# Group mean between the second and third distance of a vertical blur, in a two-layer depthwise convolution kernel

## The chip, the cores and the metric

One NeuronCore of one Trainium2 chip. The metric is device time in microseconds of one execution; lower is better. Kernel before: 13753.86 us, the median of three runs (13744.25 to 13754.44).

## The reference, cut to what matters

`x` has 16 images of 64 channels of 256 x 256 floats. Two layers follow each other.

```python
# layer 0: x1 = x + depthwise 7x7 (reflect padding) of the group-normalized x,
# with one 7x7 kernel for each image and channel
pooled  = mean(gn(x), axis=(2, 3))
weights = sigmoid(gelu(pooled @ w1 + b1) @ w2 + b2)        # 7x7 for each (image, channel)
x1 = x + conv7x7(reflect_pad(gn(x)), weights)
# layer 1: y = gn(x1), 32 groups of two channels each
y = (x1 - mean(x1 of the group)) / sqrt(var(x1 of the group) + eps)
gx, gy = sobel_x(y), sobel_y(y)
edge = mean over channels of (gx**2 + gy**2)               # one map for each image
sigma = 0.6 + 0.6 * (edge - min) / (max + 1e-6)
g = normalized exp(-offset**2 / (2 * sigma**2)), offsets -3 to 3, for each pixel
out = x1's y + blur of y along the rows with g, then along the columns with g
```

Two things matter for what follows. The mean and variance of a group of two channels are needed before y exists. The blur of an image needs its whole edge map, so it can only start when all 64 channels have been convolved.

## The kernel before, in words

**Stages.** The kernel works on one image at a time, in pairs of channels (u = 0 and 1), 32 pairs to an image; a pair is a group of the normalization. While the channels of image k are convolved, those of image k-1 are blurred. `batches` unrolls this into 17 stages: a first one with the convolution alone (`front`), 15 with both (`front` and `back`), and a last one with the blur alone. In each, `pairs` runs a body for a first pair, a loop of 30 and a last pair (`behind` is false in the first, `ahead` in the last). Between the stages stand the work on the edge map, the seam between the two halves of an image, and the tables of taps.

**How the order is set.** Every engine has its own instruction stream, written out by hand, and waits on counting semaphores. An engine runs its stream strictly in the order written. What the change touches are positions in three of these streams.

**TensorE** (`body` at L746). For a pair n: `convolve(n, 0)` (21 matmuls L701, two for the halo L706), `sobel` of channel 0 of the pair before (L688, ten matmuls), `convolve(n, 1)`, `vertical(b)`, `group_mean(n)`, `sobel` of channel 1 of the pair before, `vertical(b + 1)`. `vertical` makes three vertical differences (distances 1 to 3) of a horizontally blurred channel of the image before; for each it runs two groups of three matmuls (L676, L677, L678) into one bank pair of `ps_blur`. `group_mean` (L742) is two narrow matmuls, which the trace shows as four, that sum over the partitions the sums and sums of squares of the two channels just convolved; it waits for `summed`, that is for the second channel's sum of squares. Its result shares the PSUM tile `ps_edge` with the gradients, so the `sobel` behind it waits until the moments have been copied out.

**ScalarE** (L590). In the order of a pair: copy of the centre (L530), sum of x1 (L543), `round_blurred(b)` (L535), square of the gradients (L585), sum of squares (L550), sum of the other channel, `round_x` (L558), sum of squares of the other channel (L550, with its accumulator read), `round_blurred(b + 1)` (L535), `move_moments` (L564), `round_x`, `round_y` twice (L571), `square`, `keep_y` twice (L580). `round_blurred(b + 1)` writes the one buffer that the three matmul groups of `vertical(b)` read, and waits for all of them:

```python
act.wait_ge(hblur, HSTEPS * (b + 1))
need(act, vblur_mm, 3 * b)
nc.scalar.activation(b_parts[:, 0], ps_b, ACT.Copy).then_inc(b_high, 1)
```

`keep_y` releases the PSUM bank into which the next pair's convolution of the same channel goes.

**VectorE** (L914). Per pair, around the change: `weigh(b, 1)`, `add_pairs`, `gather(b, .., 1)`, `weigh(b, 2)`, `gather(b, .., 2)` (L844 and L854), `split_blurred(b + 1)` (L833), `moments_chain` (L879 minus_var, L882 y_shift, L886, L889 var_eps, all one or two columns wide), `weigh(b, 3)` (L844), `gather(b, .., 3)` (L857), `scale_shift` (L893, y_bias), `split_y` (L898). `scale_shift` needs y_rstd, which GpSimd computes from var_eps (L451). L898 is what `keep_y` waits for.

**GpSimd** (L468). Per pair: sums of shifted rows (L424) and their weighing (L428) for channel 1, padding of x (L442), two pair sums for the next pair's channel 0, `split_x` (L446) for the next x, `weigh_sums(b + 2, 1)` (L428), `group_rstd` (L451, waits for var_eps), `weigh_sums(b + 2, 2)` (L428), `pair_sums(b + 2, .., 3)` (L424), `weigh_sums(b + 2, 3)`, `split_x`, and the two scales. All of its operands are in SBUF.

**SyncE** (L369) issues all DMAs, in one queue: the next x, the store of a finished channel, the stream of x for the next image's statistics, and for each channel of the next pair the taps (L272, 896 KB), the taps beyond the seam (L277), the send of the halo rows to DRAM (`send_halo`, four DMAs, L292, which waits for GpSimd's `split_x`) and their fetch in another layout (`fetch_halo`, two DMAs, L305, which waits at L297 until the sent rows have landed).

Of the kernel before, what the change touches and what calls it, by code (L numbers as in the profile page):

```python
# [28 lines left out]
PAD = K // 2  # L29
# [19 lines left out]
def build(nc, x, w2_laid, mlp_laid, bands, out):  # L49
# [10 lines left out]
    with ExitStack() as ctx:  # L60
# [122 lines left out]
        def alone(wait, engine):  # L183


            wait.then_inc(held[engine], 1)
# [53 lines left out]
        def _(sp):  # L240
# [121 lines left out]
            def batch(k, front, back, stream):  # L362
                if stream:
                    if front and (not isinstance(k, int) or k > 0):
                        alone(sp.wait_ge(seam_low, k), "sp")
                    for j in range(2):
                        load_stream(C + C * k + j, k + 1, j, j)

                def body(n, i, behind, ahead):  # L369
                    if front and ahead:  # L370
                        load_x(n + 1, k, i + 1, 0)
                    if back and behind:
                        store(n - 1 - PAIRS, k - 1, i - 1, 1)
                    if front and ahead:
                        load_x(n + 1, k, i + 1, 1)
                    if stream and ahead:
                        load_stream(2 * n + C + 2, k + 1, i * 2 + 2, 0)
                    if front and ahead:
                        load_taps(n + 1, i * 2 + 2, 0)
                        load_beyond_taps(n + 1, i * 2 + 2, 0)  # L380
                    if stream and ahead:
                        load_stream(2 * n + C + 3, k + 1, i * 2 + 3, 1)
                    if front and ahead:
                        load_taps(n + 1, i * 2 + 3, 1)
                        load_beyond_taps(n + 1, i * 2 + 3, 1)
                        send_halo(n + 1, 0)
                    if back:
                        store(n - PAIRS, k - 1, i, 0)
                    if front and ahead:
                        fetch_halo(n + 1, 0)  # L390
                        send_halo(n + 1, 1)
                        fetch_halo(n + 1, 1)
                pairs(sp, k, body)

                def last_store():
                    if back:
                        store((k - 1) * PAIRS + (PAIRS - 1), k - 1, PAIRS - 1, 1)
                if front:
                    if stream:
                        alone(sp.wait_ge(streamed, C * (k + 2)), "sp")  # L400
                    for h in range(2):
                        gather_seam(k, h)
                if stream:
                    enter(k + 1, last_store)
                else:
                    last_store()
# [264 lines left out]
        def _(pe):  # L671
# [35 lines left out]
                                            start=False, stop=(t == 1))  # L707
                last.then_inc(conv_done, 1)

            def vertical(b):  # L710
                pe.wait_ge(b_low, b + 1)
                for d in range(PAD):
                    pe.wait_ge(gathered, PAD * b + d + 1)
                    banded(ps_blur[:, d], BLUR + d, (b_parts[:, 0], b_parts[:, 1])).then_inc(vblur_mm, 1)

# [29 lines left out]
            def batch(k, front, back, stream):  # L745
                def body(n, i, behind, ahead):  # L746
                    m, b = 2 * n, 2 * n - C
                    if front:
                        convolve(n, 0)
                        if behind:  # L750
                            sobel(m - 2, 0, n)
                        convolve(n, 1)
                    if back:
                        vertical(b)
                    if front and behind and not back:
                        sobel(m - 1, 1, n)
                    if front:
                        group_mean(n, behind, back)
                    if front and behind and back:
                        sobel(m - 1, 1, n + 1)  # L760
                    if back:
                        vertical(b + 1)
                pairs(pe, k, body)
                m = (k + 1) * C - 2
                if stream:
                    x_means(k + 1)
                if front:
                    sobel(m, 0, (k + 1) * PAIRS)
                if stream:
                    x_variances(k + 1)  # L770
                if front:
                    sobel(m + 1, 1, (k + 1) * PAIRS)
                    seam_gradients(k)
                if stream:
                    mlp(k + 1)
                if front:
                    seam_sums(k)
# [40 lines left out]
        def _(dve):  # L818
# [90 lines left out]
            def batch(k, front, back, stream):  # L909
# [4 lines left out]
                def body(n, i, behind, ahead):  # L914
                    m, b = 2 * n, 2 * n - C
# [16 lines left out]
                    if back:  # L932
# [3 lines left out]
                        gather(b, i, 0, 1)  # L936
                        weigh(b, 2)
                        gather(b, i, 0, 2)
                        split_blurred(b + 1)
                    if front:  # L940
                        moments_chain(n, i)
                    if back:
                        weigh(b, 3)
                        gather(b, i, 0, 3)
                    if front:
# [266 lines left out]
```

## Time and profile before

| | |
|---|---|
| median of three runs | 13753.86 us |
| the profiled execution's own time | 13766.94 us |
| its span (first to last instruction) | 13764.8 us |
| mean granted TensorE clock | 0.936 of full speed |
| busy share PE / DVE / POOL / ACT | 84% / 85% / 66% / 43% |
| mean busy share of the 16 DMA engines | 60.5% |

The profile is one execution. PE is TensorE's matmuls, PEld its weight loads, DVE VectorE, ACT ScalarE, POOL GpSimd, and SPq the queue of SyncE. A row of a timeline gives the start in us from the start of the span, the duration, the engine, the source line, the operation, output and inputs by the names in the program, how many instructions were merged ("x4"), and in brackets the idle time ahead and what ended it. Starts of an engine's instructions follow each other closer than their durations say, since they are pipelined: a wide VectorE instruction is shown as 0.68 us and the next starts 0.60 us behind it. Of L428 a page row says 1291 ns in the mean, of L893 628 ns as median with 218 as the least and 1241 as the most.

### The profile page before, as it was taken

To read this page: it belongs to the slowest core of one execution; us is meant where nothing else is said; L and a number is where in the kernel's file an instruction comes from. 1 tells how busy PE (TensorE), PEld (TensorE's weight loads), DVE (VectorE), ACT (ScalarE), POOL (GpSimd) and SP (SyncE) were. 2 spreads that over 40 slices of the span, in tenths; PEclk is the share of its full clock that TensorE was granted. 3 is DMA by queue.
4 is the path that set the end of the run, shared out by engine and by line. 5 is a ranking of instruction groups with operands and counts; after the bars stand their busy time and mean duration, and the time that the engine had idled before them with its cause. 6 is when DMAs were issued, how large, how long until landed. Compare 5 with 4: busy or idle time off the path is not lost. (4 is left out here: it accounts for less than half of the span.)

```text
span 13764.8 us, 261615 instructions
## 1 busy us (share of the span) xinstructions
PE 11583.2 (84%) x55136; PEld 9545.2 (69%) x55136; DVE 11644.5 (85%) x18775; ACT 5882.2 (43%) x10913; POOL 9025.3 (66%) x9767
## 2 busy tenths in 40 slices
PE   4779889797997979799797988979799797979955
PEld 3657767676776767677676776767677676767744
DVE  3249889797997979899797988979799797979978
ACT  2334444343443434444343444444344443444411
POOL 1127667576776757577575766767577675757766
PEclk8889999898998989999898999989899898989976
DMA  6556566566666666566666656666566666665600
GB/s 185 164 152 184 164 190 186 162 186 169 181 179 171 185 166 186 165 186 185 165 186 167 185 154 193 185 170 185 163 184 176 177 183 166 185 168 158 162 29 29
DMA packets 3172525, 2311.13 MB, mean 168 GB/s; under 512 B 136784, under 2 KB 2911952, under 8 KB 3172304
## 3 DMA queue, kind: packets, MB, share of 16 engines
q1 hardware_dynamic: 3172432, 2310.29, 60.5%
q14 instruction: 84, 0.69, 0.0%
q8 instruction: 9, 0.15, 0.0%
HBM read 2010.04 MB, written 427.66 MB: 177 GB/s over the span
## 5 line engine op out<-in xcount | busy, mean ns | idle before, releaser
L701 PE MATMUL ps_conv<-x_parts,taps 128*128 128x512 f32 x21504 | 5382.7, 406 | 615.7 <-ACT images L580 531.8
L701 PEld LDWEIGHTS ps_conv<-x_parts,taps 128*128 128x128 f32 x21504 | 4113.8, 193 | 1677.9 <-issue 547.0
L424 POOL TENSOR_TENSOR pair_sum<-images 128x512 f32 (+1 forms) x3072 | 3210.2, 1059 | 1609.6 <-DVE ps_b L829 1183.5
L428 POOL TENSOR_TENSOR pair_sum<-pair_sum,gauss 128x512 f32<-128x512 f32 x3072 | 3942.0, 1291 | 42.7
L688 PE MATMUL ps_edge<-y_parts,band 128*128 128x512 f32 x10400 | 2738.8, 411 | 442.7 <-issue 212.3
L676 PE MATMUL ps_blur<-b_parts,band 128*128 128x512 f32 x6144 | 2524.7, 411 | 358.2 <-DVE b_parts L833 342.9
L688 PEld LDWEIGHTS ps_edge<-y_parts,band 128*128 128x128 f32 x10400 | 1937.4, 194 | 884.5 <-issue 420.9
L829 DVE TENSOR_TENSOR ps_b<-ps_b,pair_sum 128x512 f32<-128x512 f32 x3072 | 2136.8, 696 | 228.9 <-POOL pair_sum L428 154.9
L844 DVE TENSOR_TENSOR ps_blur<-ps_blur,gauss 128x512 f32<-128x512 f32 x3072 | 2074.7, 689 | 193.3 <-PE ps_blur L678 192.4
L543 ACT ACTIVATE junk<-ps_conv,shift 128x512 f32<-128x512 f32 x1024 | 706.5, 690 | 3167.9 <-PE ps_conv L706 3167.1
L677 PE MATMUL ps_blur<-b_parts,band 128*128 128x256 f32 x6144 | 1765.3, 287 | 0.0
L678 PE MATMUL ps_blur<-b_parts,band 128*128 128x256 f32 x6144 | 1763.3, 287 | 0.0
L906 DVE TENSOR_TENSOR edges<-ps_edge,edges 128x1024 f32<-128x1024 f32 x1024 | 1245.8, 1217 | 418.9 <-ACT ps_edge L585 418.6
L446 POOL TENSOR_TENSOR x_parts<-x_raw,x_parts 128x524 fp32r<-128x524 f32 x1024 | 1352.6, 1322 | 244.1 <-ACT x_parts L558 244.1
L676 PEld LDWEIGHTS ps_blur<-b_parts,band 128*128 128x128 f32 x6144 | 1200.1, 195 | 413.9 <-issue 207.8
L854 DVE TENSOR_TENSOR result<-ps_blur,result 128x512 f32<-128x512 f32 x2048 | 1395.2, 681 | 56.5
L678 PEld LDWEIGHTS ps_blur<-b_parts,band 128*128 128x128 f32 x6144 | 1197.4, 195 | 287.8
L585 ACT ACTIVATE ps_edge<-ps_edge,y_rstd 128x1024 f32<-128x1024 f32 x1024 | 1110.4, 1084 | 412.4 <-PE ps_edge L688 411.9
L677 PEld LDWEIGHTS ps_blur<-b_parts,band 128*128 128x128 f32 x6144 | 1205.2, 196 | 20.1
L535 ACT ACTIVATE b_parts<-ps_b 128x512 fp32r<-128x512 f32 x1024 | 612.4, 598 | 1401.6 <-DVE ps_b L829 992.9
L580 ACT ACTIVATE images<-ps_conv,y_bias,y_rstd 128x512 f32 (+1 forms) x1024 | 795.4, 780 | 957.1 <-DVE y_parts L898 957.1
L571 ACT ACTIVATE y_parts<-ps_conv,y_shift 128x512 fp32r<-128x512 f32 x1024 | 665.2, 687 | 832.1 <-DVE y_shift L882 800.2
(124 smaller groups left out, 10715.9 us busy)
## 6 DMA issues: line engine op xcount, KB each, us to landing
taps<-tap_table SPq DMA_DIRECT2D x1024, 896.0 KB, 7.5
x_raw<-in_x SPq DMA_DIRECT2D x1024, 256.0 KB, 3.5
out<-result SPq DMA_DIRECT2D x1024, 256.0 KB, 2.9
halo<-halo_rows SPq DMA_DIRECT2D x1024, 170.0 KB
tap_beyond<-tap_table SPq DMA_DIRECT2D x576, 224.0 KB, 5.0
taps<-tap_beyond SPq DMA_DIRECT2D x1024, 126.0 KB
x_stream<-in_x SPq DMA_DIRECT2D x496, 256.0 KB, 3.5
seam<-in_x SPq DMA_DIRECT2D x496, 256.0 KB, 5.4
```

What stands on the lines that cost most here:

```text
L424: pool.tensor_tensor(pair_sum[:, d - 1], slot(i, u, -d), slot(i, u, d), ALU.add).then_inc(sums, 1)
L428: pool.tensor_tensor(pair_sum[:, d - 1], pair_sum[:, d - 1], gauss[:, d], ALU.mult).then_inc(weighted, 1)
L446: pool.tensor_tensor(x_parts[:, u, 1], x_raw[:, u], x_parts[:, u, 0].bitcast(F32), ALU.subtract).then_inc(x_low, 1)
L676: nc.tensor.matmul(ps[:, :, :], band[:, kind, 0], part, start=(j == 0), stop=False)
L677: nc.tensor.matmul(ps[:, 0], band[:, kind, 1], part[:, 1], start=False, stop=False)
L678: last = nc.tensor.matmul(ps[:, 1], band[:, kind, 2], part[:, 0], start=False, stop=(j == len(parts) - 1))
L688: last = nc.tensor.matmul(ps_edge[:, g], band[:, kind, variant], part(s, hl), start=(j == 0 and hl == 0), stop=(j == len(terms) - 1 and hl ...
L701: nc.tensor.matmul(ps_conv[:, u], taps[:, u, tp * K + d], x_parts[:, u, xp, :, d:d + W], start=(j == 0 and d == 0), stop=False)
L829: nc.vector.tensor_tensor(ps_b, ps_b, pair_sum[:, d - 1], ALU.add).then_inc(hblur, 1)
L844: nc.vector.tensor_tensor(ps_blur[:, d - 1], ps_blur[:, d - 1], gauss[:, d], ALU.mult).then_inc(weighed, 1)
L854: nc.vector.tensor_tensor(result[:, u], ps_blur[:, d - 1], result[:, u], ALU.add).then_inc(gathered, 1)
L906: nc.vector.tensor_tensor(edges[:, :, :, :], ps_edge[:, :, :, :], edges[:, :, :, :], ALU.add).then_inc(edge_add, 1)
```

## The change

Three things are moved; nothing is added or taken away.

1. TensorE: in the 15 stages with both parts, `group_mean` runs inside `vertical(b)`, ahead of the matmuls of the third distance, in place of behind them.
2. VectorE: `split_blurred(b + 1)` runs behind `moments_chain` in place of ahead of it.
3. SyncE: `send_halo(n + 1, 0)` goes ahead of the second `load_taps` and `load_beyond_taps`, and `fetch_halo(n + 1, 0)` ahead of the store.

```diff
--- before.py
+++ after.py
@@ -381,13 +381,15 @@
                     if stream and ahead:
                         load_stream(2 * n + C + 3, k + 1, i * 2 + 3, 1)
                     if front and ahead:
+                        send_halo(n + 1, 0)
+                    if front and ahead:
                         load_taps(n + 1, i * 2 + 3, 1)
                         load_beyond_taps(n + 1, i * 2 + 3, 1)
-                        send_halo(n + 1, 0)
+                    if front and ahead:
+                        fetch_halo(n + 1, 0)
                     if back:
                         store(n - PAIRS, k - 1, i, 0)
                     if front and ahead:
-                        fetch_halo(n + 1, 0)
                         send_halo(n + 1, 1)
                         fetch_halo(n + 1, 1)
                 pairs(sp, k, body)
@@ -707,9 +709,11 @@
                                             start=False, stop=(t == 1))
                 last.then_inc(conv_done, 1)
 
-            def vertical(b):
+            def vertical(b, between=None):
                 pe.wait_ge(b_low, b + 1)
                 for d in range(PAD):
+                    if between is not None and d == PAD - 1:
+                        group_mean(*between)
                     pe.wait_ge(gathered, PAD * b + d + 1)
                     banded(ps_blur[:, d], BLUR + d, (b_parts[:, 0], b_parts[:, 1])).then_inc(vblur_mm, 1)
 
@@ -751,10 +755,10 @@
                             sobel(m - 2, 0, n)
                         convolve(n, 1)
                     if back:
-                        vertical(b)
+                        vertical(b, (n, behind, back) if front else None)
                     if front and behind and not back:
                         sobel(m - 1, 1, n)
-                    if front:
+                    if front and not back:
                         group_mean(n, behind, back)
                     if front and behind and back:
                         sobel(m - 1, 1, n + 1)
@@ -936,10 +940,10 @@
                         gather(b, i, 0, 1)
                         weigh(b, 2)
                         gather(b, i, 0, 2)
-                        split_blurred(b + 1)
                     if front:
                         moments_chain(n, i)
                     if back:
+                        split_blurred(b + 1)
                         weigh(b, 3)
                         gather(b, i, 0, 3)
                     if front:
```

## Rows read from the trace of the kernel before

**Rows 1.** The page: engines, and a DMA issue with KB, median us to landing.
```profile
PE 11583.2 (84%) x55136; PEld 9545.2 (69%) x55136; DVE 11644.5 (85%) x18775; ACT 5882.2 (43%) x10913; POOL 9025.3 (66%) x9767
...
taps<-tap_table SPq DMA_DIRECT2D x1024, 896.0 KB, 7.5
```

**Rows 2.** Source view of L889, first stage of the 15: first and last start.
```profile
L889 DVE TENSOR_SCALAR var_eps<-var x32: 153/154/155, 970.5 to 1679.6; 128x1 f32<-128x1 f32 x32
```

**Rows 3.** Timeline of VectorE in one pair: start us, us, engine, line, operation.
```profile
7138.03 0.68 DVE L833 TENSOR_TENSOR b_parts<-ps_b,b_parts 128x512 fp32r<-128x512 f32 x1
7138.63 0.66 DVE L879 SCALAR_TENSOR_TENSOR minus_var<-moments 128x1 f32<-128x1 f32 x1
...
7139.52 0.15 DVE L889 TENSOR_SCALAR var_eps<-var 128x1 f32<-128x1 f32 x1
...
7141.14 0.62 DVE L893 TENSOR_SCALAR y_bias<-y_shift,y_rstd 128x2 f32<-128x2 f32 x1
```

**Rows 4.** Timeline of GpSimd in the same pair.
```profile
7134.72 2.04 POOL L424 TENSOR_TENSOR pair_sum<-images 128x512 f32 x2
...
7137.98 1.29 POOL L428 TENSOR_TENSOR pair_sum<-pair_sum,gauss 128x512 f32<-128x512 f32 x1
...
7140.45 1.29 POOL L428 TENSOR_TENSOR pair_sum<-pair_sum,gauss 128x512 f32<-128x512 f32 x1
7141.69 1.09 POOL L424 TENSOR_TENSOR pair_sum<-images 128x512 f32 x1
```

**Rows 5.** Timeline of ScalarE in the same pair.
```profile
7135.84 0.20 ACT L550 ACTIVATION_READ_ACCUMULATOR junk<-ps_conv,shift 128x1 f32 x1
7136.71 0.60 ACT L535 ACTIVATE b_parts<-ps_b 128x512 fp32r<-128x512 f32 x1 [0.67 <-PE ps_blur L678]
7137.21 0.17 ACT L564 ACTIVATE moments<-ps_edge 128x2 f32<-128x2 f32 x1
...
7142.62 0.78 ACT L580 ACTIVATE images<-ps_conv,y_bias,y_rstd 128x512 f32 x1 [0.86 <-DVE y_parts L898]
```

**Rows 6.** Timeline of TensorE from the same pair into the next.
```profile
7135.58 0.40 PE L676 MATMUL ps_blur<-b_parts,band 128*128 128x512 f32 x1
...
7136.51 0.50 PE L742 MATMUL ps_edge<-x_sums,mean_of 128*128 128x2 f32 x4
...
7143.54 3.03 PE L701 MATMUL ps_conv<-x_parts,taps 128*128 128x512 f32 x12 [0.69 <-ACT images L580]
```

**Rows 7.** Timeline around two other boundaries of GpSimd, VectorE beside it.
```profile
1382.90 1.35 DVE L879 SCALAR_TENSOR_TENSOR minus_var<-moments 128x1 f32<-128x1 f32 x1
1382.94 1.30 POOL L428 TENSOR_TENSOR pair_sum<-pair_sum,gauss 128x512 f32<-128x512 f32 x1
...
12644.11 0.21 DVE L879 SCALAR_TENSOR_TENSOR minus_var<-moments 128x1 f32<-128x1 f32 x1
12644.21 1.28 POOL L428 TENSOR_TENSOR pair_sum<-pair_sum,gauss 128x512 f32<-128x512 f32 x1
```

**Rows 8.** Timeline of VectorE in the last pair of a stage.
```profile
7393.31 0.22 DVE L893 TENSOR_SCALAR y_bias<-y_shift,y_rstd 128x2 f32<-128x2 f32 x1
```

**Rows 9.** Timeline of SyncE's queue in the pair of rows 3.
```profile
7134.84 0.38 SPq L272 DMA_DIRECT2D taps<-tap_table  x1
...
7138.18 1.27 SPq L292 DMA_DIRECT2D halo_rows<-x_parts  x4
```

**Rows 10.** Waits in the 15 stages: us in total, times, longest.
```profile
POOL x_raw L442 <- DMA x_raw<-in_x: 148.5, 180, 3.7
...
PE ps_conv L706 <- DMA halo<-halo_rows: 16.9, 37, 1.1
```

**Rows 11.** Waits of SyncE's queue in the 15 stages.
```profile
SPq L297 <- DMA halo_rows<-x_parts: 1341.1, 1737, 2.6
```

**Rows 12.** Timeline in the first stage, SyncE's queue and TensorE.
```profile
414.28 1.23 SPq L292 DMA_DIRECT2D halo_rows<-x_parts  x4
...
429.11 1.10 PE L701 MATMUL ps_conv<-x_parts,taps 128*128 128x512 f32 x4
```

## The prediction

> **What bounds the kernel now.** I read the page first. TensorE and VectorE are both at 84 to 85% [rows 1], which says only that the loop over pairs of channels matters and that neither engine alone is full. So I asked for the starts of one instruction that runs once in a pair, the last of the moments chain (L889), in each of the 15 stages in which both the convolution of one image and the blur of the one before run [rows 2]. In the first of them 32 lie between 970.5 and 1679.6 us, 31 periods of 22.87 us; the same working on the other 14 gives 22.74 to 23.00, and the mean of the 15 is 22.91. Fifteen times 32 periods are 11.0 ms of the 13.8, so the change is judged by what it does to that period. Then I took one pair whose period is the shortest that recurs, 22.63 us (its convolution starts at 7120.91, the next at 7143.54), and read its engines side by side [rows 3 to 6].
>
> TensorE is not what ends this period: ahead of the next convolution at 7143.54 it sits idle for 0.69 us until ScalarE's L580 has released the buffer [rows 5, 6]. L580 waits for VectorE's L898, that for y_bias (L893), that follows the moments chain, and here stands what is worth seeing in the trace. minus_var (L879) is one column wide, yet takes 0.66 us: it starts at 7138.63 and ends at 7139.29, just behind the end of GpSimd's L428 (7137.98 + 1.29 = 7139.27). y_bias does the same: it starts at 7141.14 and ends at 7141.76, just behind the end of the next L428 (7140.45 + 1.29 = 7141.74) [rows 3, 4]. Where nothing holds them, minus_var takes 0.21 us [rows 7] and y_bias 0.22 [rows 8]. VectorE's wide instructions show no such stretch, L833 with its one SBUF input among them [rows 3]. So these narrow instructions, all of whose operands are in SBUF, wait until GpSimd's instruction is over. GpSimd in turn runs without a gap from L424 at 7134.72 to the end of L428 at 7139.27 and then waits for var_eps. The period is closed by this loop: VectorE's tail, GpSimd's pair sums, split of x and weighing, the moments chain, y_rstd, y_bias, L898, L580, convolution.
>
> **The group mean ahead of the third distance.** Nothing is added in number; four narrow matmuls (0.50 us) stand before the third distance of the first blur in place of behind it [rows 6]. They need the second sum of squares, whose accumulator read ends at 7135.84 + 0.20 = 7136.04, while TensorE reaches that place at 7135.58 [rows 5, 6]. So TensorE idles 0.46 us, runs the four to about 7136.6, and the third distance (0.93 us, from 7135.58 to 7136.51 before) to about 7137.5. The point of the edit would be earlier moments, but ScalarE runs round_blurred (L535) ahead of move_moments (L564), and L535 waits for all three distances: it started 0.20 us after the third, and L564 0.50 us after L535 [rows 5]. Now L535 starts at about 7137.7 and L564 at 7138.2 in place of 7137.21. The moments come 1.0 us later, not earlier. The gradient matmuls (L688), which wait for them, and all behind them shift by 1.0 us too; TensorE is then free near 7143.9 (7143.54 less the idle 0.69, plus 1.0), still ahead of the 7144.5 at which L580 is worked out below to release the buffer. By itself this part costs nothing at first: the moments at 7138.4 are covered by L428, which holds minus_var to 7139.27 anyway. If that cover were gone, it would cost 0.35 us a pair, from 7138.03, when VectorE is free, to 7138.4.
>
> **The moments chain ahead of split_blurred.** VectorE is free for it at 7138.03 (where L833 started), waits for the moments to about 7138.4, and is then held by L428 to 7139.27. So var_eps starts at 7139.52 as before: the move gains nothing, because L428 started at 7137.98, before VectorE gets there at all. Behind it, though, now stands split_blurred, 0.60 us from start to start (7138.03 to 7138.63), which used to fill a time in which minus_var would have been held [rows 3]. With it all that follows var_eps moves by 0.60, and y_bias from 7141.14 to 7141.74.
>
> What 0.60 us is worth is decided at the next boundary of GpSimd. y_bias had waited there to 7141.74, the end of L428, so the bare delay would be hidden up to that point. But GpSimd's next instruction, L424, starts at 7141.69 [rows 4], and y_bias would come 0.05 us after that start. Both spacings count from var_eps, GpSimd's through y_rstd and VectorE's through L833, L844 and L857, so this order recurs in every pair. Who wins such a race the trace of before shows [rows 7]: minus_var 0.04 us ahead of an L428 took 1.35 us (1382.90 against 1382.94: it lost), minus_var 0.10 ahead of another took 0.21 (12644.11 against 12644.21: it won). An instruction of VectorE must start between 0.04 and 0.10 us ahead of GpSimd's; y_bias is behind it. It is held for the whole of L424, which takes 1.02 to 1.09 us (two in 2.04; one in 1.09) [rows 4], and ends at about 7142.76 in place of 7141.76. L898, L580 and the next convolution keep their distances: **plus 1.0 us a pair.** The bounds are nothing (it is let in at the boundary, where it ended before) and 1.1.
>
> The Trainium skill (SBUF — State Buffer, SBUF: two separate sides) says that VectorE and GpSimd take one pair of SBUF ports as an exclusive lock, that it is also needed by a VectorE instruction with two SBUF inputs or in a two-port mode, and that whichever starts first keeps it for the whole instruction. The held durations agree. By its words alone the minus_var that started 0.04 ahead should have won, where the trace shows that it lost [rows 7]; a y_bias moved to within 0.04 ahead of L424 would cost nothing by the rule and 1.0 us by the rows.
>
> **SyncE.** The four sends of the first halo (L292, 1.27 us to issue) move ahead of the second load of taps (L272) and its rows beyond the seam (L277), and the fetch (L305) ahead of the store [rows 9]. The sends wait for x_low and went out at 7138.18, so the taps, issued at 7134.84, now go out at about 7139.5 and land, by the 7.5 us of the page [rows 1], at 7147. That is 3.5 us into the next pair's first convolution, and they are wanted by its second one, behind 21 matmuls of 0.25 us (12 in 3.03) [rows 6] and the gradients. So they are covered; so is the store, some 2 us later. In return the halo rows no longer travel behind 896 KB of taps; SyncE waited 1341 us in the 15 stages for such rows to land (L297) [rows 11]. What SyncE loses there comes back as late x_raw: GpSimd's padding waited 148.5 us for it in 480 pairs [rows 10], 0.31 us each, which is about the distance of the mean period 22.91 from 22.63. With fetches and loads an estimated 0.5 to 1 us earlier against the next convolution, I take off 0.22 us of those 0.28 (bounds 0 and 0.28), nearer the full gain as late pads occur in fewer than half of the pairs.
>
> The Trainium skill (DMA: Bandwidth & Descriptors, Queues, rings and completion order) says that descriptors of one queue are taken in ring order on each DMA engine, which speaks for this gain. It also leaves the second send of each pair behind the taps, now issued later; by that the gain would be nil.
>
> **The other stages.** The first stage has no blur, so group mean and chain stay where they are; its sends went out at 414.28, so the taps follow at 415.5, land at 423 and are wanted at 429.11 [rows 12]. The last stage has only the blur, with no group mean and no chain. In the last pair of each of the 15 stages GpSimd is idle: nothing holds y_bias (0.22 us, [rows 8]), so only the 0.60 us of split_blurred count, less some 0.15 us by which minus_var can start earlier: plus 0.45 us.
>
> **The sum.** 15 x 31 = 465 pairs x 1.0 = +465; 465 x 0.22 = -102; 15 x 0.45 = +7: +370 us. On the profiled execution (13766.9 us, span 13764.8) that is 14137; the median of the three runs is 13 us below it, so 14124 us. The period should be 22.91 + 1.0 - 0.22 = 23.7 us.
>
> **Rivals.** (1) The lock is won: y_bias gets in before L424 in most pairs, because L833 is shorter behind the chain or GpSimd's row of instructions later than worked out. Then it ends at 7141.76 to 7141.96 (start 7141.74 plus 0.22), 0 to 0.2 us later than before, and the SyncE gain stays: 465 x (0 to 0.2 - 0.22) + 7 = -95 to -2, 13660 to 13752. It decides at a start 0.15 us earlier against L424. For it: the margin is a tenth of a microsecond. Against: both chains start at var_eps and repeat to 0.02 us. Chance 0.12, split between faster (0.07) and same (0.05). (2) The SyncE order gains nothing, but the rest holds: +472, 14226. For it: the second send still follows taps. Chance 0.2, within my range. (3) The SyncE order hurts: the first halo is fetched with the later taps ahead of it in the DMA engines, and TensorE waits for it at L706 in each pair. Such a wait lasted 16.9 us / 37 = 0.46 us before [rows 10]. With the gain of the order gone as well that is 14226 + 465 x 0.46 = 14440. For it: the first halo's fetch used to follow taps that had gone out 4.7 us earlier. Against: its own rows now land before the taps are issued, and the fetch need not wait for them. Chance 0.06. (4) The moments really come earlier and the edit works as it is named: even then minus_var reaches GpSimd's L428 0.05 us after it started, so nothing changes in this pair; the result is that of the forecast. The forecast with it has 0.62.
>
> The range, 14010 to 14240 us, holds the forecast and rival 2, and goes below for a fifth of the pairs in which the lock is won. About 0.2% is what a measurement of this kernel can tell from no change. Faster by more than that: 0.07; within: 0.05; slower: 0.88.
>
> **What would show it.** After: L893 at a median near 1.05 us in place of 0.63 and ending with L424, not L428; L564 1.0 us later after the convolution's start; L879 at 0.8 to 0.9 us as it starts when the moments arrive; a short idle of VectorE before L879 for L564 of 0.3 to 0.4 us in each pair; TensorE idle for L550 before L742; the wait of L701 for L580 still there at about 1 us; waits of GpSimd for x_raw down to under 50 us; a period of 23.7 us. The forecast is wrong if L893 stays at 0.2 to 0.6 us, or if the halo matmuls (L706) begin to wait.

## The result and the profile after

The changed kernel takes 14147.5 us, the median of four runs (14145.7 to 14150.43), against 13749.06 us for the kernel before on the same chip: a ratio of 1.0295, 95% interval 1.028 to 1.031, 2.95% slower. The prediction said 14124 us, range 14010 to 14240. In the changed kernel lines are numbered 2 higher up to `vertical`, then 4 higher: y_bias is now L897, minus_var L883, split_blurred L837, and GpSimd's sums and weighing are L426 and L430.

First the busy times of the page, then the starts of var_eps in the first of the 15 stages (they answer to [rows 1, 2]):

```profile
PE 11871.4 (84%) x55136; PEld 9702.0 (69%) x55136; DVE 11798.7 (83%) x18775; ACT 5878.2 (42%) x10913; POOL 8998.5 (64%) x9767
```

```profile
L893 DVE TENSOR_SCALAR var_eps<-var x32: 153/154/157, 970.5 to 1705.7; 128x1 f32<-128x1 f32 x32
```

The busy shares have hardly moved, and VectorE's is lower, 83% in place of 85. The period says what the shares do not: (1705.7 - 970.5) / 31 = 23.72 us in place of 22.87. Over the 15 stages it is 23.71 in the mean in place of 22.91. So 0.805 us x 480 pairs = 386 us, against the 383.5 by which the span grew.

Now one pair, whose convolution starts at 7122.48 and the next at 7146.16, engine by engine. VectorE, to be laid beside [rows 3]:

```profile
7140.06 0.78 DVE L883 SCALAR_TENSOR_TENSOR minus_var<-moments 128x1 f32<-128x1 f32 x1 [0.36 <-ACT moments L566]
...
7141.07 0.15 DVE L893 TENSOR_SCALAR var_eps<-var 128x1 f32<-128x1 f32 x1
7141.14 0.68 DVE L837 TENSOR_TENSOR b_parts<-ps_b,b_parts 128x512 fp32r<-128x512 f32 x1
7141.74 0.69 DVE L848 TENSOR_TENSOR ps_blur<-ps_blur,gauss 128x512 f32<-128x512 f32 x1
7142.62 0.75 DVE L861 SCALAR_TENSOR_TENSOR result<-ps_blur,y_mean,result 128x512 f32<-128x512 f32 x1 [0.19 <-DVE ps_blur L848]
7143.29 1.09 DVE L897 TENSOR_SCALAR y_bias<-y_shift,y_rstd 128x2 f32<-128x2 f32 x1
7144.29 0.74 DVE L902 SCALAR_TENSOR_TENSOR y_parts<-ps_conv,y_shift,y_parts 128x512 fp32r<-128x512 f32 x1
```

GpSimd in the same pair, as in [rows 4]:

```profile
7139.55 1.28 POOL L430 TENSOR_TENSOR pair_sum<-pair_sum,gauss 128x512 f32<-128x512 f32 x1
7141.49 0.55 POOL L453 TENSOR_TENSOR y_rstd<-var_eps,minus_half 128x1 f32 x1 [0.67 <-DVE var_eps L893]
7142.01 1.30 POOL L430 TENSOR_TENSOR pair_sum<-pair_sum,gauss 128x512 f32<-128x512 f32 x1
7143.25 1.10 POOL L426 TENSOR_TENSOR pair_sum<-images 128x512 f32 x1
```

Everything up to var_eps stands where it did: 7141.07 is 18.59 us into the pair, and before it was 7139.52 - 7120.91 = 18.61. split_blurred now follows it, so y_bias comes 2.22 us behind var_eps in place of 1.62. y_bias starts at 7143.29, 0.04 us behind the start of L426 at 7143.25, takes 1.09 us in place of 0.62, and ends at 7144.38, just behind L426's end (7143.25 + 1.10 = 7144.35). minus_var does the same with L430: 7139.55 + 1.28 = 7140.83, and minus_var ends at 7140.84.

ScalarE and TensorE, as in [rows 5, 6]:

```profile
7137.42 0.20 ACT L552 ACTIVATION_READ_ACCUMULATOR junk<-ps_conv,shift 128x1 f32 x1
7139.36 0.60 ACT L537 ACTIVATE b_parts<-ps_b 128x512 fp32r<-128x512 f32 x1 [1.74 <-PE ps_blur L680]
7139.86 0.17 ACT L566 ACTIVATE moments<-ps_edge 128x2 f32<-128x2 f32 x1
...
7145.24 0.78 ACT L582 ACTIVATE images<-ps_conv,y_bias,y_rstd 128x512 f32 x1 [0.84 <-DVE y_parts L902]
```

```profile
7137.68 0.61 PE L746 MATMUL ps_edge<-x_sums,mean_of 128*128 128x2 f32 x4 [0.36 <-ACT junk L552]
...
7140.12 2.57 PE L690 MATMUL ps_edge<-y_parts,band 128*128 128x512 f32 x10 [0.80 <-issue]
...
7146.16 0.70 PE L703 MATMUL ps_conv<-x_parts,taps 128*128 128x512 f32 x2 [0.66 <-ACT images L582]
```

The moments are copied out at 7139.86, 17.38 us into the pair; before it was 7137.21 - 7120.91 = 16.30. So they come 1.08 us later. TensorE waits 0.36 us ahead of the group mean, 0.80 ahead of the gradients and 0.66 ahead of the next convolution. VectorE waits 0.36 us for the moments, time in which minus_var would have been held anyway.

SyncE's queue, as in [rows 9], and three groups of waits in the 15 stages (us in total, times, longest), as in [rows 10]:

```profile
7139.74 1.23 SPq L292 DMA_DIRECT2D halo_rows<-x_parts  x4
7141.18 0.40 SPq L272 DMA_DIRECT2D taps<-tap_table  x1
```

```profile
DVE minus_var L883 <- ACT moments L566: 176.4, 465, 2.6
...
PE ps_conv L703 <- ACT images L582: 166.1, 255, 0.8
...
POOL x_raw L444 <- DMA x_raw<-in_x: 58.3, 28, 3.7
```

The taps go out 18.70 us into the pair and no longer 13.93, and TensorE never waits for them within a stage. GpSimd's waits for x_raw fell from 148.5 us in 180 places to 58.3 in 28. Two of the signs that the prediction named came out otherwise: these waits are not under 50 us, and the wait ahead of the next convolution is 0.66 us, not about 1.

### The profile page after: what moved, and what is told of

Read it like the earlier page. It is cut to its first block and busy times, and to the rows that moved or that the text cites. A ratio compares the mean times of both kernels' runs of the same rounds, so it can differ in the third digit from the quotient of the medians.

```text
span 14148.3 us, 261615 instructions
## 1 busy us (share of the span) xinstructions
PE 11871.4 (84%) x55136; PEld 9702.0 (69%) x55136; DVE 11798.7 (83%) x18775; ACT 5878.2 (42%) x10913; POOL 8998.5 (64%) x9767
## 5 line engine op out<-in xcount | busy, mean ns | idle before, releaser
L426 POOL TENSOR_TENSOR pair_sum<-images 128x512 f32 (+1 forms) x3072 | 3211.0, 1060 | 1580.6 <-DVE ps_b L833 1185.9
L430 POOL TENSOR_TENSOR pair_sum<-pair_sum,gauss 128x512 f32<-128x512 f32 x3072 | 3941.0, 1291 | 42.7
L690 PE MATMUL ps_edge<-y_parts,band 128*128 128x512 f32 x10400 | 2914.1, 431 | 600.0 <-issue 370.1
L678 PE MATMUL ps_blur<-b_parts,band 128*128 128x512 f32 x6144 | 2564.0, 417 | 361.7 <-DVE b_parts L837 361.7
L690 PEld LDWEIGHTS ps_edge<-y_parts,band 128*128 128x128 f32 x10400 | 2059.4, 206 | 1136.5 <-issue 633.7
L587 ACT ACTIVATE ps_edge<-ps_edge,y_rstd 128x1024 f32<-128x1024 f32 x1024 | 1108.5, 1082 | 427.5 <-PE ps_edge L690 426.9
L460 POOL TENSOR_TENSOR y_mean<-moments,x_mean 128x1 f32 (+1 forms) x512 | 98.3, 192 | 1644.2 <-DVE result L861 1644.0
L582 ACT ACTIVATE images<-ps_conv,y_bias,y_rstd 128x512 f32 (+1 forms) x1024 | 795.7, 780 | 720.7 <-DVE y_parts L902 719.0
```

Source lines behind the costliest of these rows:

```text
L426: pool.tensor_tensor(pair_sum[:, d - 1], slot(i, u, -d), slot(i, u, d), ALU.add).then_inc(sums, 1)
L430: pool.tensor_tensor(pair_sum[:, d - 1], pair_sum[:, d - 1], gauss[:, d], ALU.mult).then_inc(weighted, 1)
L678: nc.tensor.matmul(ps[:, :, :], band[:, kind, 0], part, start=(j == 0), stop=False)
L690: last = nc.tensor.matmul(ps_edge[:, g], band[:, kind, variant], part(s, hl), start=(j == 0 and hl == 0), stop=(j == len(terms) - 1 and hl ...
```

## The experiments

Kernels of one group ran on one chip with the kernel before beside them, whose median was 13700.7 us beside e1 to e4, 13762.0 beside e5 to e8 and 13702.1 beside e9 to e12. e1 to e4 and e9 to e12 ran on the same chip, e5 to e8 on another. So I compare inside a group. The last column of this table is the mean over the 15 stages of the period between var_eps instructions, worked out as above. (The 22.91 us of the kernel before come from the profiled execution of 13766.9 us; there is no profile of it from the chip of e1 to e4.)

| kernel | median us | ratio to before (95% interval) | us against before | period us |
|---|---|---|---|---|
| e1 VectorE's move only | 14091.9 | 1.0289 (1.0272 to 1.0306) | +391 | 23.63 |
| e2 TensorE's move only | 13767.4 | 1.0057 (1.004 to 1.0075) | +67 | 22.94 |
| e3 SyncE's move only | 13626.2 | 0.9948 (0.9931 to 0.9964) | -75 | 22.63 |
| e4 all but SyncE's | 14130.6 | 1.0315 (1.0298 to 1.0332) | +430 | 23.73 |
| e5 changed, GpSimd waits for y_bias | 13831.0 | 1.005 (1.0033 to 1.0066) | +69 | 23.01 |
| e6 changed, y_bias on ScalarE | 13736.9 | 0.9985 (0.9975 to 0.9995) | -25 | 22.84 |
| e7 changed, moments first on ScalarE | 14109.5 | 1.0248 (1.0231 to 1.0265) | +347 | 23.65 |
| e8 before, SyncE's move, y_bias on ScalarE | 13427.3 | 0.9756 (0.974 to 0.9772) | -335 | 22.24 |
| e9 changed, two matmuls more | 14102.6 | 1.0285 (1.0268 to 1.0302) | +401 | 23.64 |
| e10 TensorE's move, two matmuls more | 13725.3 | 1.0018 (1.0009 to 1.0028) | +23 | 22.85 |
| e11 changed, again | 14132.5 | 1.031 (1.0293 to 1.0327) | +430 | 23.71 |
| e12 all but SyncE's, again | 14134.9 | 1.031 (1.0293 to 1.0327) | +433 | 23.71 |

**Which of the three moves costs the time (e1 to e4).** Each of the first three has one hunk of the change and no other; e4 has VectorE's and TensorE's.

```diff
# e1: VectorE's hunk alone
-                        split_blurred(b + 1)
                     if front:
                         moments_chain(n, i)
                     if back:
+                        split_blurred(b + 1)
# e2: TensorE's hunks alone (the first of them)
+                    if between is not None and d == PAD - 1:
+                        group_mean(*between)
...
# e3: SyncE's hunk alone
+                        send_halo(n + 1, 0)
                         load_taps(n + 1, i * 2 + 3, 1)
                         load_beyond_taps(n + 1, i * 2 + 3, 1)
-                        send_halo(n + 1, 0)
...   (and fetch_halo ahead of the store, as in the change)
```

Expected of e1:

> Of the three moves only VectorE's is made: split_blurred behind the moments chain. My theory (y_bias now comes just behind the start of GpSimd's third pair sum and is held for its whole length): period 22.91 + 1.0 = 23.9 us, median y_bias 1.05 to 1.1 us, about 13749 + 465 x 1.0 + 7 = 14220 us. Rival A (what costs is the moments that come 1.0 us later, not the lock): the moments come when they did, so within 30 us of before. Rival B (only the 0.60 us of split_blurred is added to the path, no lock): 13749 + 465 x 0.6 = 14030 us.

Expected of e2:

> Of the three moves only TensorE's is made: the group mean ahead of the third distance. My theory: moments come 1.0 us later after the convolution's start, but split_blurred fills VectorE until 17.7 us into the pair and GpSimd's weighing holds minus_var until 18.36 anyway, so the period stays at 22.9 us and the time within 20 us of 13749. Rival A (late moments are the cost): 14150 us or more.

Expected of e3:

> Of the three moves only SyncE's is made. My theory: the first halo's rows no longer land behind the taps, so x_raw is late in fewer pairs, GpSimd's waits for it drop from 148.5 us to under 60, period 22.91 - 0.2 = 22.7 us, about 13655 us. Rival (the order gains nothing, as the second send follows the taps): 13749 us.

Expected of e4:

> The changed kernel with SyncE's order of before. My theory: plus 0.15 to 0.22 us in each pair against the changed kernel, 14220 to 14250 us, with GpSimd's waits for x_raw back at 100 us or more. Rival (the order gains nothing): 14147 us, as the changed kernel.

e1 settles the main question. Only split_blurred has moved, the moments come as early as ever, and the time is nearly that of the whole change. The timeline of a pair of e1, GpSimd and VectorE beside each other:

```profile
5293.89 1.31 POOL L428 TENSOR_TENSOR pair_sum<-pair_sum,gauss 128x512 f32<-128x512 f32 x1
5293.94 1.27 DVE L879 SCALAR_TENSOR_TENSOR minus_var<-moments 128x1 f32<-128x1 f32 x1
...
5297.62 1.09 POOL L424 TENSOR_TENSOR pair_sum<-images 128x512 f32 x1
5297.67 1.07 DVE L893 TENSOR_SCALAR y_bias<-y_shift,y_rstd 128x2 f32<-128x2 f32 x1
```

Both boundaries are shown here. minus_var starts 0.05 us behind GpSimd's L428 and is held for 1.27 us, so moments that are there in time do not help. y_bias starts 0.05 us behind L424 and is held for 1.07. Against e3 on the same chip, in whose pairs x_raw is in time too, e1 has 23.63 - 22.63 = 1.00 us more per pair and 14091.9 - 13626.2 = 466 us more in all: 465 pairs at 1.0 us, the term of the prediction. Rival B, the bare 0.60 us, would have been 279. Yet e1 is 128 us below the 14220 that I had expected: I had put the 1.0 us on top of the mean period of before, late x_raw and all. e1 has SyncE's order of before, and still its waits for x_raw are far from 148.5 us:

```profile
POOL x_raw L442 <- DMA x_raw<-in_x: 58.6, 28, 3.7
```

Against the kernel before it costs 391 us, which I read as 466 for the hold, less 75 for a lateness that went away.

e2 missed what I expected. The late moments were to cost nothing and cost 67 us. I had compared TensorE with the longer pair of the full change. With TensorE's move alone the pair is short, and its own work reaches the end. In e2 there is no idle time between the last blur matmul and the next convolution:

```profile
5299.97 0.28 PE L678 MATMUL ps_blur<-b_parts,band 128*128 128x256 f32 x1
5300.09 1.10 PE L701 MATMUL ps_conv<-x_parts,taps 128*128 128x512 f32 x4
```

They start 0.12 us apart, the spacing inside a group of these matmuls, and the pair takes 22.74 us at the least in place of 22.63. The other part of the 67 us is in stretched pairs, of some 24.3 us, that e9 and e10 are about.

e3 gained: its period is 22.63 us, that of a pair with nothing late, and the waits of GpSimd for x_raw fell to 62.3 us:

```profile
POOL x_raw L444 <- DMA x_raw<-in_x: 62.3, 41, 3.7
```

It is 75 us faster than before, where I had expected 94. e4 missed: it took 14130.6 us where I had expected 14220 to 14250, and without SyncE's new order its waits for x_raw were 58.4 us as well, not 100 or more. It lay only 39 us above e1, which the late moments of e2 can account for. That left nothing for SyncE's move to have saved in the changed kernel.

**SyncE's move in the changed kernel (e11, e12).** Both kernels ran side by side, the changed kernel unaltered and with SyncE's order of before.

```diff
# e12 against the changed kernel
-                        send_halo(n + 1, 0)
-                    if front and ahead:
                         load_taps(n + 1, i * 2 + 3, 1)
                         load_beyond_taps(n + 1, i * 2 + 3, 1)
-                    if front and ahead:
-                        fetch_halo(n + 1, 0)
+                        send_halo(n + 1, 0)
                     if back:
                         store(n - PAIRS, k - 1, i, 0)
                     if front and ahead:
+                        fetch_halo(n + 1, 0)
```

Expected of e11:

> The changed kernel unaltered, beside the others on one chip: 1.025 to 1.03 of the kernel before.

Expected of e12:

> The changed kernel with SyncE's order of before, beside the changed kernel on one chip. Theory (in pairs of 23.6 us x_raw is in time with either order, as GpSimd's waits for it say, 58.3 and 58.4 us): within 15 us of the changed kernel. Rival (my prediction's own account): 90 us slower than it.

They differ by 2.4 us (e11 lies just above its expected 1.025 to 1.03), and e12's waits of GpSimd for x_raw are those of the changed kernel:

```profile
POOL x_raw L442 <- DMA x_raw<-in_x: 58.4, 28, 3.7
```

So in pairs of 23.7 us the order of SyncE's DMAs makes no difference. What goes with the lateness is the length of the pair: the waits for x_raw are 58 to 59 us in each kernel whose period is over 23.6 us (the changed kernel, e1, e4, e7, e9, e11, e12), with either order, and 94.4 us in e2, with 22.94. That a longer pair gives the loads the time they lacked is my reading of this; no run varied the length alone.

**Is it the hold by GpSimd? (e5, e6, e7).** All three start from the changed kernel.

```diff
# e5: GpSimd, one wait more
                         weigh_sums(b + 2, 2)
+                        if front:
+                            alone(pool.wait_ge(chain, CHAIN * n + CHAIN), "pool")
                         pair_sums(b + 2, i + 1, 0, 3)
# e6: y_bias on ScalarE, none on VectorE
-                        scale_shift(n, i)
                         split_y(n, 0)
...   (in ScalarE's stream)
                         round_y(n, 0)
+                        bias_y(n, i)      # activation(y_bias, y_shift, Copy, scale=y_rstd)
                         round_y(n, 1)
# e7: ScalarE copies the moments first
-                        round_blurred(b + 1)
                     if front:
                         move_moments(n, back)
+                    if back:
+                        round_blurred(b + 1)
```

Expected of e5:

> The changed kernel with one wait added and nothing taken away: GpSimd waits for y_bias before its third pair sum, so that y_bias finds GpSimd idle. My theory: y_bias falls from 1.08 to 0.22 us and ends about 0.8 us earlier; then TensorE, free 22.8 us into the pair, and VectorE end nearly together: period 22.85 to 22.9 us, 14147 - 465 x 0.83 = about 13760 us, although work was only made to wait. Rival (y_bias is slow for another reason, such as its place behind a wide instruction or a late y_rstd): the added wait helps nothing, 14147 us or more.

Expected of e6:

> The changed kernel with y_bias computed by ScalarE, between its two round_y, and not by VectorE. My theory: VectorE's path loses the 1.0 us from y_bias to split_y, which then starts 20.8 us into the pair; the bound is then TensorE, which is free at 22.85 us because of the late moments: period 22.85 to 22.9 us, 13750 to 13765 us. Rival (late moments alone make the period): no change from 14147 us.

Expected of e7:

> The changed kernel with ScalarE's move_moments ahead of the second round_blurred, so that the moments are out as soon as the group mean is, about 1.3 us earlier. My theory: VectorE reaches the chain at 17.1 us and is held by GpSimd's weighing until 18.36 as in the changed kernel, so the period stays at 23.7 us and the time at 14147 us within 20; TensorE only idles longer before the next convolution. Rival A (late moments are the cost): 13680 to 13750 us.

In e5 nothing was taken away, a wait was added, and the kernel lost most of the cost: 69 us above before in place of some 400. The timeline shows VectorE's y_bias and then GpSimd's sum behind it:

```profile
5291.39 0.15 DVE L895 TENSOR_SCALAR var_eps<-var 128x1 f32<-128x1 f32 x1
...
5293.61 0.22 DVE L899 TENSOR_SCALAR y_bias<-y_shift,y_rstd 128x2 f32<-128x2 f32 x1
```

```profile
5294.21 1.09 POOL L426 TENSOR_TENSOR pair_sum<-images 128x512 f32 x1 [0.60 <-DVE y_bias L899]
```

y_bias starts at the same distance behind var_eps (2.22 us: 5293.61 against 5291.39; in the changed kernel 7143.29 against 7141.07), finds GpSimd idle and takes 0.22 us. That is the hold, shown by itself: same instruction, same neighbours, same y_rstd. I had expected 13760 us and it took 13831; the period is 23.01 us in place of 22.85 to 22.9. Its shortest pairs are 22.74 us long, bound by TensorE as in e2, and others are stretched. e6 removes the instruction from VectorE and ends 25 us below before; against the 13749 us that I had reckoned from, I had expected 1 to 16 us above. e7 brings the moments 1.5 us earlier (about 15.9 us into the pair in place of 17.4), and the time stays 347 us above before, as y_bias is still held (lines of the trace: busy us, mean ns):

```profile
L898 DVE TENSOR_SCALAR y_bias<-y_shift,y_rstd 128x2 f32<-128x2 f32 x512 | 542.7, 1060 | 29.8 <-POOL y_rstd L453 29.8
```

Rival A, that late moments are the cost, falls with e1 and e7. Yet e7 lies about 50 us nearer to the kernel before than the changed kernel does (347 against 398, on different chips): late moments may have a small cost too. For e7 I had expected 14147 us within 20, and it took 14109.5.

**What the late moments cost (e9, e10).** The changed kernel has pairs of 24.40 us. In these the ten gradient matmuls take 4.12 us in place of 2.57:

```profile
5342.43 4.12 PE L690 MATMUL ps_edge<-y_parts,band 128*128 128x512 f32 x10 [0.80 <-issue]
```

The windows of a plain pair and of a stretched one; behind the five engines' busy times stands the granted clock:

```profile
5301.11:5324.79 23.68, 21.86 (x106) 17.91 (x107) 22.41 (x36) 11.24 (x21) 17.38 (x20) 1.00 0.63 179
5324.79:5349.19 24.40, 23.25 (x106) 19.09 (x107) 23.12 (x38) 11.16 (x21) 18.11 (x20) 0.93 0.65 184
```

The clock is 1.00 in the one and 0.93 in the mean of the other. The lost time lies in the gradient group: over its 4.12 us the granted clock is 0.59, so for most of it the clock is at its lower level, 1.2 in place of 2.4 GHz, and eight of its ten matmuls follow each other 0.43 us apart in place of 0.24.

```profile
5342.43:5346.55 4.12, 4.12 (x11) 3.29 (x12) 3.88 (x8) 1.11 (x2) 3.46 (x4) 0.59 0.44 129
```

What TensorE did before it is in its timeline: 0.36 us idle, the narrow group mean, the third distance, 0.80 us idle. In the kernel before nothing was idle ahead of the group mean, and 0.46 us ahead of the gradients:

```profile
7137.47 2.58 PE L688 MATMUL ps_edge<-y_parts,band 128*128 128x512 f32 x10 [0.46 <-issue]
```

The Trainium skill (TensorE: Matmul & The Clock Gate, Part 1: The HAM clock gate) says that a gate halves the array's clock where TensorE was little busy of late; the counts below and the next two kernels agree, with idle times under 1 us each.

The idle times alone do not say which pair it hits: the plain pair above has the same 0.36 and 0.80 us. Counting the groups of ten gradient matmuls that take over 3 us, of 1040 in an execution, gives 48 in the kernel before, three at each of the 16 changes of stage. The changed kernel has 161; the 113 more all stand in the pairs, behind the 0.80 us of idle time, where 352 others are not stretched. e2 has 91. e1 and e3, whose moments are not late, have 48, and so has e7, where the 0.36 us stay and the 0.80 are gone (5282.90 is its last blur matmul):

```profile
5281.53 0.61 PE L747 MATMUL ps_edge<-x_sums,mean_of 128*128 128x2 f32 x4 [0.36 <-ACT junk L552]
...
5283.02 2.49 PE L691 MATMUL ps_edge<-y_parts,band 128*128 128x512 f32 x10
```

In a stretched pair ScalarE's instructions behind the gradients come late, and so does the next convolution:

```profile
5346.58 0.69 ACT L573 ACTIVATE y_parts<-ps_conv,y_shift 128x512 fp32r<-128x512 f32 x1 [2.58 <-PE ps_edge L690]
5347.17 1.08 ACT L587 ACTIVATE ps_edge<-ps_edge,y_rstd 128x1024 f32<-128x1024 f32 x1
5348.16 0.78 ACT L582 ACTIVATE images<-ps_conv,y_bias,y_rstd 128x512 f32 x1
```

Counted from the first gradient matmul, the second rounding of y (L573) starts after 4.15 us in place of 2.61, L582, behind it and the square in ScalarE's stream, after 5.73 in place of 5.12, and the next convolution, at 5349.19, after 6.76 in place of 6.04. That is the 0.72 us by which this pair is longer. I filled the first idle time with two wide matmuls whose result is overwritten:

```diff
# e9 on the changed kernel, e10 on e2 (in e2 the wait stood at this place)
+                    pe.wait_ge(gathered, PAD * b + d + 1)
                     if between is not None and d == PAD - 1:
+                        nc.tensor.matmul(ps_blur[:, d], band[:, BLUR, 0], b_parts[:, 0], start=True, stop=True)
+                        nc.tensor.matmul(ps_blur[:, d], band[:, BLUR, 0], b_parts[:, 1], start=True, stop=True)
                         group_mean(*between)
-                    pe.wait_ge(gathered, PAD * b + d + 1)
```

Expected of e9:

> The changed kernel with two wide matmuls more in the 0.46 us in which TensorE waits for the sum of squares ahead of the group mean; what they write is overwritten by the third distance. Theory (in the changed kernel the granted clock halves during the gradient matmuls of some pairs, 4.12 us for ten in place of 2.57, because TensorE idles both ahead of the group mean and behind the third distance; this stretches pairs to 24.4 us): with one of the two idle times filled no gradient group is stretched, the mean clock goes from 0.92 to 0.936 and the time falls by 30 to 50 us against the changed kernel beside it. Rival (the stretched groups come from something else, or cost nothing because GpSimd's loop makes up for them): within 15 us of the changed kernel.

Expected of e10:

> Only TensorE's move, with the same two wide matmuls in its new idle time. It was 0.57% slower than the kernel before without them. Theory (about half of that is the clock, the other half TensorE, now free only 22.74 us into a pair that used to take 22.63): 0.1 to 0.3% slower than before. Rival (all of it is the later moments): 0.5 to 0.6% slower still.

The same 300 us in the middle of the execution, first of the changed kernel, then of e9:

```profile
5300.00:5600.00 300.00, 284.35 (x1331) 232.92 (x1331) 278.91 (x440) 140.09 (x262) 216.90 (x238) 0.96 0.62 178
```

```profile
5300.00:5600.00 300.00, 280.98 (x1372) 229.75 (x1371) 283.68 (x446) 143.32 (x269) 221.75 (x242) 1.00 0.62 180
```

The clock goes from 0.96 to 1.00 there and from 0.923 to 0.937 over the span. e9 is 30 us faster than the changed kernel beside it (e11), and e10 23 us slower than before where e2 was 67. Adding work that nobody reads made both faster, and both have 48 stretched gradient groups again, though all 465 idle times of 0.80 us are still there. The 30 us of e9 are the least of the 30 to 50 that I had expected. What remains in e10 is TensorE's end: in 305 of its 480 pairs the next convolution starts without idle time and 22.7 to 22.8 us behind the last.

**A version that beats both (e8).** The prediction's account says that y_bias was held for 0.4 us already in the kernel before. e8 takes the kernel before, SyncE's move, and y_bias on ScalarE.

```diff
# e8 on the kernel before; SyncE's hunk of the change as well
-                        scale_shift(n, i)
                         split_y(n, 0)
...   (in ScalarE's stream)
                         round_y(n, 0)
                         round_y(n, 1)
+                        bias_y(n, i)
```

Expected of e8:

> The kernel before with SyncE's new order and with y_bias on ScalarE behind both round_y. My theory: in the kernel before y_bias was held for 0.4 us and took 0.54 us of VectorE's path; without it split_y starts at 20.2 us and the period is 22.15 to 22.3 us: 13749 - 465 x 0.7 = about 13425 us. Rival (the convolution chain on TensorE bounds the pair at 22.6 us): 13650 us.

VectorE goes from L865 to split_y (L906) with nothing between, and ScalarE has y_bias done (L579, 0.30 us) well before `keep_y` needs it (L587 at 5322.81):

```profile
5321.25 0.75 DVE L865 SCALAR_TENSOR_TENSOR result<-ps_blur,y_mean,result 128x512 f32<-128x512 f32 x1 [0.19 <-DVE ps_blur L852]
5321.92 0.74 DVE L906 SCALAR_TENSOR_TENSOR y_parts<-ps_conv,y_shift,y_parts 128x512 fp32r<-128x512 f32 x1
```

```profile
5321.61 0.30 ACT L579 ACTIVATE y_bias<-y_shift,y_rstd 128x2 f32<-128x2 f32 x1
...
5322.81 0.77 ACT L587 ACTIVATE images<-ps_conv,y_bias,y_rstd 128x512 f32 x1
```

It takes 13427.3 us where 13425 was expected, 2.4% less than before and by the two ratios 5.2% less than the changed kernel (0.9756 / 1.0295 = 0.948), with a period of 22.24 us.

## Why the prediction was right, and where it was not

**The main term** was right, by its own steps. y_bias is held for a whole L424 (now L426) because it starts 0.04 us behind it: +1.0 us in each of 465 pairs was forecast. e1 against e3 gives 466 us and 1.00 us of period. The mean of y_bias over the changed kernel's execution is 1055 ns and its median 1078, where 1050 was forecast. The Trainium skill's rule (SBUF — State Buffer, SBUF: two separate sides), an exclusive lock of the port pair for a whole instruction, agrees with e5: 0.22 us with GpSimd idle, 1.09 beside it.

**The moments** came 1.08 us later, as forecast, because ScalarE has round_blurred ahead of the copy. VectorE's idle 0.36 us ahead of minus_var was forecast as 0.3 to 0.4.

**The group mean "costs nothing at first"** is a step that failed. It costs 67 us alone (e2), and in the changed kernel the 30 us that e9 gives back, and about 39 by e4 against e1. The covers I had named hold for VectorE. I left out two things. With an idle time of 0.36 us more, and the other grown from 0.46 to 0.80, TensorE ran 113 gradient groups mostly at its lower clock. And TensorE's free time in the kernel before was 0.85 us (from 7142.69, when its blur matmuls were through, to 7143.54), less than the delay of about 1.0.

**SyncE's term, -102 us** is the other step that failed, in its cause. The difference between the mean period of 22.91 and the 22.63 us of a pair with nothing late, 0.28 us, did vanish. But it vanishes with SyncE's old order too (e1's waits for x_raw; e11 and e12, 2.4 us apart). I subtracted a gain for a part that had none in the changed kernel.

**The sum** came out better than its terms. In periods, by the steps as they turned out: 22.91 - 0.28 (x_raw in time) + 1.00 (e1 against e3) + 0.08 (e11 against e1) = 23.71 us. I had 22.91 - 0.22 + 1.0 + 0 = 23.69. The lateness gave 0.06 us more than I took off, and the group mean cost 0.08 us that I did not add; the two misses nearly cancel, and that is luck. In time the forecast of +370 us stands against 398 in the first comparison and 430 on the chip of e1 to e4 and e11. There the kernel before itself was faster, so that only 75 us of lateness could go, in place of 0.28 us x 480 = 134.

**Rivals.** The lock was not won by y_bias and the late halo did not occur. That earlier moments would not help was right (e1: minus_var held for 1.27 us with moments there in time). Rival 2, SyncE's order gains nothing, was true of the order and wrong in its time, 14226 us, as the lateness went away without it.

**Open.** The last pairs of the stages (+7 us) were not measured apart. Why the kernel before takes 13701 us on one chip, in both groups there, and 13749 to 13762 elsewhere, while the changed kernel moves by 15 us, was not tried; it would fit that x_raw is late by different amounts and only short pairs feel it. Of the 0.08 us that late moments cost a pair of the changed kernel, e9 gives back 0.07, so there it is nearly all the clock; in e2, 44 of 67 us came back, and the rest, TensorE's end, is argued from its missing idle time.

## What to carry to other kernels

Where a narrow VectorE instruction with operands in SBUF takes three times as long as it should and ends with a GpSimd instruction, its place in time matters more than its length: a shift of 0.6 us can cost 1.0, and a wait added to GpSimd, or the instruction given to ScalarE, can give it all back. Before moving a producer earlier, follow its result through the in-order stream of each engine that passes it on: here ScalarE had another instruction ahead that waited for the very work that was pushed back. Ask too what new idle time the move gives TensorE. And a lateness seen in the profile belongs to the length of the loop as it was; if the change makes the loop longer it may go away by itself, and must not be credited to another part.

## What the runs showed of the hardware

- VectorE's instruction must start some way ahead of GpSimd's to get in. In the trace of before 0.04 us ahead lost and 0.10 ahead won [rows 7]; 0.04 and 0.05 us behind lost, in the changed kernel and in e1. When it wins, minus_var takes 0.21 us and nothing holds it; when it loses, it ends with GpSimd's instruction.
- Behind idle times of 0.36 and 0.80 us around a narrow matmul group, 113 of 465 gradient groups ran mostly at the lower of TensorE's two clocks (4.12 us in place of 2.57). With two matmuls put into the first idle time (e9), or with the second gone (e7), none did, and over the same 300 us e9's granted clock was 1.00 in place of 0.96.
- A stretched pair of 24.40 us, if the next is not stretched, is followed by a short one of 23.03 (76 times in the changed kernel): the two together take 47.43 us, two plain ones 47.36. A pair that is stretched right behind another takes 24.29 in place of 23.68; there are 35 of these, which makes 21 of the 30 us that e9 gave back.
